# One loading queue or two at the start of a two-graph kernel

**Profile.** The page is one execution under the profiler, slowest core; times in us unless marked ns, Lnnn a source line. Parts: engine busy times, 40 slices in busy tenths (PEclk is TensorE's granted clock), DMA queues, the critical chain, the costliest instruction groups (busy, mean ns, idle before and its releaser), DMA issues.

```text
span 119.6 us, 2336 instructions; the slowest of 8 cores (118.5 to 119.6 us)
## 1 busy us (share of the span) xinstructions
PE 113.1 (95%) x802; PEld 105.3 (88%) x802; DVE 91.0 (76%) x257; ACT 60.6 (51%) x126; POOL 58.2 (49%) x85
## 2 busy tenths in 40 slices
PE   4969999999999999999999999999999999999990
PEld 4959779889999699889999999988898899999980
DVE  0649437899399992799998479998996999398662
ACT  4056753199528140468604685897946964150000
POOL 2305990459309970468955994043530003995000
PEclk9999999999999999999999999999999999999999
DMA  3899999889930000000000000000000000002222
GB/s 100 182 282 305 325 332 341 212 190 311 330 131 1 5 0 0 0 0 5 0 0 3 5 0 0 0 0 0 5 0 0 0 0 0 5 0 80 98 88 88
DMA packets 5371, 10.24 MB, mean 86 GB/s; under 512 B 624, under 2 KB 1904, under 8 KB 5232
## 3 DMA queue, kind: packets, MB, share of 16 engines
q1 hardware_dynamic: 5360, 10.10, 27.9%
HBM read 9.05 MB, written 1.05 MB: 84 GB/s over the span
## 4 chain that ended last, share of the span: by engine, by line
PE 75%; DVE 11%; DMA 5%; issue 3%; ACT 2%; POOL 2%; SPq 1%; POOLq 0%; DVEq 0%
PE ps L633 69%; DMA xs<-in_x 5%; PE ps L732 3%; DVE st_x L978 2%; DVE wide L1120 2%; DVE xs L1093 1%; POOL rs_x L295 1%; PE ps L654 1%; DVE hy_lo L1112 1%; PE ps L785 1%; DVE terms_s L1180 1%; DVE inc L1124 1%; DVE inct L1129 1%; DVE r L1098 1%; PE ps L823 1%
## 5 line engine op out<-in xcount | busy, mean ns | idle before, releaser
L633 PE MATMUL ps<-hy_lo,inc 128*128 128x256 f32 x96 | 22.6, 281 | 1.2 <-DVE hy_lo L1013 1.2
L633 PE MATMUL ps<-hy_hi,inc 128*128 128x258 f32 (+1 forms) x96 | 23.6, 292 | 0.0
L633 PE MATMUL ps<-w_hi,r 128*128 128x256 f32 (+1 forms) x96 | 19.4, 320 | 0.0
L633 PEld LDWEIGHTS ps<-hy_lo,inc 128*128 128x128 f32 x96 | 16.8, 189 | 1.4 <-DVE hy_lo L1013 1.4
L633 PE MATMUL ps<-r,inct 128*128 128x256 f32 x96 | 17.3, 281 | 0.0
L633 PEld LDWEIGHTS ps<-hy_hi,inc 128*128 128x128 f32 x96 | 16.9, 189 | 0.2
L633 PE MATMUL ps<-wk_hi,r 128*128 128x258 f32 (+1 forms) x64 | 16.8, 341 | 0.2 <-DVE r L1098 0.2
L633 PEld LDWEIGHTS ps<-w_hi,r 128*128 128x128 f32 x96 | 14.1, 188 | 1.3
L633 PEld LDWEIGHTS ps<-r,inct 128*128 128x128 f32 x96 | 13.9, 188 | 0.1
L633 PEld LDWEIGHTS ps<-wk_hi,r 128*128 128x128 f32 x64 | 11.1, 188 | 1.7 <-DVE r L1098 0.4
L372 POOL TENSOR_TENSOR r<-y,r 128x256 fp32r<-128x256 f32 x8 | 5.9, 762 | 12.7 <-ACT r L533 12.7
(11 more groups left out here) (114 smaller groups left out, 257.3 us busy)
## 6 DMA issues: line engine op xcount, KB each, us to landing
wide<-in_adj SPq DMA_DIRECT2D x8, 256.0 KB, 7.6
adjt<-in_adj_t SPq DMA_DIRECT2D x4, 512.0 KB, 15.6
rest_row<-in_rest SPq DMA_DIRECT2D x1, 1152.5 KB, 16.1
xs<-in_x SPq DMA_DIRECT2D x4, 256.0 KB, 7.7
y<-in_w_t SPq DMA_DIRECT2D x2, 512.0 KB, 9.5
out_dram<-xs SPq DMA_DIRECT2D x8, 128.0 KB, 1.7
y<-in_wk SPq DMA_DIRECT2D x1, 768.0 KB, 18.5
w_n<-in_w SPq DMA_DIRECT2D x1, 512.0 KB, 17.0
```

Of the source, the lines that this page charges most:

```text
L633: return pe.matmul(dst, stationary, moving, start=first, stop=last, skip_group_check=True)
```

**Old kernel.**

| what | before |
|---|---|
| time, median of 3 runs (122.18, 122.4, 134.1) | 122.4 us |
| the profiled execution's own time | 121.42 us |
| its span (first to last instruction, slowest core) | 119.6 us |
| spans of the eight cores | 118.5 to 119.6 us |
| TensorE busy (matmuls) | 113.1 us, 95% |
| VectorE busy | 91.0 us, 76% |
| ScalarE busy | 60.6 us, 51% |
| chain that ended last: TensorE / VectorE / DMA | 75% / 11% / 5% |
| bytes by DMA, all of SyncE's and the output's in one queue | 10.10 MB, 27.9% of 16 engines |

**Reference program.**

```python
h = jnp.maximum(_layernorm(x, axis=-1), 0.0)
x = x + _L0_gnn_ref(h, adj, W1, b1, gamma, beta, W2, b2)   # hypergraph_conv twice
h = jnp.maximum(_layernorm(x, axis=-1), 0.0)
x = x + _L1_gnn_ref(h, adj, Wv, bv, aw, ab, Wk, bk)        # attention weights times adj

def hypergraph_conv(x, adj, W, b):
    H = (adj != 0).astype(x.dtype)
    w = adj.reshape(N, -1)[:, :C]
    xw = jnp.einsum('ncd,hd->nch', x, W)
    Dn = jnp.einsum('nce,ne->nc', H, w)      # then 1 / Dn where Dn > 0
    Be = H.sum(axis=1)                       # then 1 / Be where Be > 0
    m = Be[:, :, None] * jnp.einsum('nce,nch->neh', H, xw)
    return Dn[:, :, None] * jnp.einsum('nce,neh->nch', H, m) + b
```

**Modification.** Before, SyncE issued the two loads of `x` of graph 0 among the `adj` tiles. Now ScalarE issues the two loads of `x` of graph 0, ahead of its first wait and its first activation, and SyncE begins with the four `adj` tiles of graph 0. What is moved, the buffers, the semaphores and all that follows are as before.

```diff
@@ block.sync
-            load_x(0, 0)
-            load_adj(0, 0)
-            load_x(0, 1)
-            for t in range(1, TI):
+            for t in range(TI):
                 load_adj(0, t)
             sp.dma_start(cols_c[:, :], cols).then_inc(ld_cols, 16)
             sp.dma_start(flat(w1_f), w1_t).then_inc(ld_w1, 16)
@@ block.scalar
         def _(act):
+            for h in range(2):
+                act.dma_start(xs[0][:, 2 * h:2 * h + 2, :].rearrange("p c n -> p (c n)"),
+                              x[0, h]).then_inc(ld_x[0][h], 16)
             act.wait_ge(made_ones, 1)
             act.activation(tables_in[:, :], tables_in[:, :], ACT.Exp)
```

**Estimate beforehand.** The prediction took the second half of x of graph 0 to bound the first nine microseconds, the rest following with the same spacing; 0 to 1.2 us won, likeliest 0.4, gave 122.0 us, range 121.0 to 123.2 us.

**After the run.** Run time went up by 2.0%.

With `x` of graph 0 on ScalarE's queue the kernel takes 124.63 us (median of 4 runs, 124.03 to 124.87); before it took 122.29 us (median of 4 runs, fastest 121.63). The ratio is 1.0197, with a 95% interval of 1.0159 to 1.0234: 2.3 to 2.4 us slower, which is clear of noise, while the interval leaves open whether it is more than 2%. In some executions cores of a die ran at a lower clock for most of the time (134.1 us is such a one), and the ratios leave these out.

A forecast was written before the change was run, and what follows sets the result against it.

The forecast's parts named there:

- What bounds the start: First nine microseconds: the second half of x, landing at 7.42 us, holds up the first low-part product, at 8.90 us.
- The first half of `x` ... should land 0.5 to 0.8 us later: Start: adj tile 0 runs beside this load, on hand at 3.40 us before; first high part moves from 6.09 to about 6.7.
- the hole in the traffic: Transfers at 68 GB/s between 5 and 6 us; if it stays, second half near 7 us, gain 0.4 us or none.
- The gain on the second half: Second half of x issued some 0.5 us earlier; at most 1.2 us won if it lands by about 6.
- The prediction's other side: Start loads: with equal shares the second half of x ends with adj tile 1, 1 us more, 123.4 us; no separate chance.
- ScalarE's issues: Ahead of ScalarE's table load: two issues cost it about 0.8 us, long before its first use at 6.09 us.

**Why the prediction was wrong.**

The main cause of the measured outcome: with both SyncE's and ScalarE's queue filled from 0.7 us on, the first half of `x` is complete only when 0.71 to 0.87 MB have moved on a core, instead of 0.43 to 0.57 MB, and the two cores of each pair (0-1, 2-3, 4-5, 6-7) no longer move the same: by 3.5 us one has 0.30 to 0.35 MB, the other 0.47 to 0.57 MB. The slower core of each pair has too little when its traffic nearly stops at 4 to 5.5 us, and gets its `x` 2.3 to 3.4 us later than before (6.10 to 7.22 us instead of 3.40 to 3.84 us). TensorE, idle meanwhile, then ran at half its clock on three of these cores. The kernel went from 122.29 to 124.63 us, ratio 1.0197. 122.0 us was predicted, with a range of 121.0 to 123.2 us: the direction and the range both missed.

Point by point:

- *What bounds the start.* The prediction took the second half of `x`, landing at 7.42 us, as what the first low-part product waits for, and held that what this stage wins or loses goes to the end once. The second part was right: from the start of the next stage (the products with the transposed incidence) to the end core 5 takes 105.3 us before and 105.2 us after. The first held for cores 0, 2 and 5 of the kernel before and not for the others: on core 7 the chain ran through the first half, on cores 1, 4 and 6 through TensorE's own matmuls from 1.62 us on, and on core 3 through a load of weights. Core 0, from which it was read, had the latest second half of all eight. After the change the chain ran through the first half on the three slowest cores, 0, 5 and 7, and through the second half on the other five.
- *The step that failed: "The first half of x ... should land 0.5 to 0.8 us later".* On cores 1, 3, 4 and 6 it came 0.2 to 0.6 us later, about as said or less. On cores 0, 2, 5 and 7 it came 2.3 to 3.4 us later. The step had been worked out from one core's rows, and took no account of the other seven, of which the slowest sets the time. The prediction also had the hole in the traffic in hand (68 GB/s between 5 and 6 us) and applied it only to the second half. The first half had stood 0.4 to 1.1 us ahead of 4.5 us, where the hole begins on core 0; a delay that keeps it ahead of the hole cost 0.6 us at most, and one that does not, 2.3 us or more.
- *The gain on the second half.* It was to come by 6 us or near 7 us. VectorE took it up later than before on every core, at 7.47 to 9.67 us against 5.77 to 7.44 us. The prediction's other side had named this: the second half would end together with `adj` tile 1, 1 us later, at 123.4 us, which stood outside its own range. With one queue alone, but an `adj` tile ahead of each half of `x`, the kernel took 0.78% (0.44 to 1.12%) longer than before, about 1 us. So the mechanism and its price were right, and it is less than half of the loss; after the change it bounds cores 1, 2, 3, 4 and 6 (119.7 to 121.0 us) and not the three that set the time.
- *The clock.* The prediction had nothing on it. In the slow cores TensorE stood idle for 1.5 to 2.4 us ahead of its first real work, and the granted clock then fell to its lower level, 1.2 GHz (0.50 to 0.52 from 10 to 12 us), for some 3 us. With ten more identity matmuls to fill the time the clock stayed at 1.00, 2.4 GHz, and the ratio was 1.0121 instead of 1.0197: about 0.9 us of the 2.4, though the two intervals overlap a little (from 1.0159 to 1.0172). On the two cores where `x` was as late as ever (6.39 and 7.07 us) the way from `x` to the next stage took 1.06 and 0.85 us less. The length of the idle time alone doesn't decide it: with only the first half of `x` moved to ScalarE, core 2 stood idle for 2.00 us at the same place and kept a mean clock of 0.999.
- *ScalarE's issues.* That they cost its other work nothing was right: its table load moved from 0.72 to 1.64 us, and its first use of data was at 6.7 us or later on every core.

That it is the second queue at work, and not ScalarE's queue, is shown from two sides. With the queues exchanged, so that `x` went by SyncE's, it was as uneven (3.88 to 4.02 us on four cores, 5.40 to 6.03 us on the others; ratio 1.0143). With ScalarE's queue kept and the `adj` tiles held until the first half had landed, all eight cores had it by 3.17 to 3.70 us. With one queue and the order that two evenly served queues would give, the cores of a pair were at most 0.73 us apart. In the five kernels with two queues 19 of the 20 pairs were 1.2 to 3.2 us apart and one 0.51 us, and by 3.5 us the two cores of a pair differed by 0.12 to 0.26 MB, against 0.01 to 0.15 MB in the three kernels with one queue. Which share of the 2.4 us is the order and which the uneven pairs isn't separated exactly: the order alone cost 0.78%, the full change with its clock kept up 1.21% (0.70 to 1.72%), and the difference between these two isn't clear of noise.

The Trainium skill bears on two of these steps. In "DMA: Bandwidth & Descriptors", section "Issuing engines are not separate DMA queues", it says that transfers started by different engines run on the same 16 DMA engines and interleave, and that issuing from several engines saves only the time to issue, usually small. The trace agrees that nothing is gained (the moved issues take 0.4 us each), but measured here there was also a price: 1.97% over the kernel before, against 0.78% for the same order in one queue; the measurement decides. In "HBM Reference", section "Specifications (TRN2)", it says that two cores share the bandwidth of a memory domain. The pairs seen here fit that. An even split is what it gives as the rule with both cores streaming; in the first microseconds the trace shows 337 against 233 GB/s.

Why two queues make a pair uneven, and what nearly stops the traffic between 4 and 6 us, was not settled. That the two cores of a pair compete for a common memory is argued from the pattern, not shown by taking one of them away.

**What to carry to other kernels.**

A second issuing queue isn't a second transport: before moving a load there, ask which transfers it will now run level with, and whether the first one needed can bear it. Look at every core of the kernel before and after, not at one, since the slowest core sets the time, and a loss like this one shows first in the spread: 1.1 us between the eight cores before, 3.2 us after. Count the bytes that must move before the first needed load is complete, here 0.5 MB before and 0.8 MB after. A load that lands shortly ahead of a stop in the traffic has a cliff behind it, and an engine left idle by such a delay may pay again in its clock.

**What the runs showed of the hardware that was not expected.**

- The traffic of most cores nearly stops once, for 0.5 to 1 us at about 4 to 6 us: 47 GB/s on core 0 before and 4 GB/s on core 0 after, each between 4.5 and 5.5 us. In the profiles of all eight kernels 52 of the 64 cores have a half microsecond with at most 74 GB/s between 3.5 and 6.5 us, and the other 12 one with 78 to 127 GB/s. It came with one queue and with two; its cause is open.
- With two queues at work one core of each pair was ahead by 0.5 to 3.2 us in its first load (by 1.2 us or more in 19 of 20 pairs), with one queue by at most 0.73 us. Which of the two it was changed from kernel to kernel (cores 1, 3, 4, 6 were early after the change, cores 0, 2, 5, 7 with the queues exchanged).
- In the kernel after the change early and late cores needed about the same bytes before their first 256 KB load was complete, 0.71 to 0.87 MB; the time at which it landed, 4.0 to 7.2 us, followed from when these had moved.
- The granted clock fell to a mean of 0.52 from 10 to 12 us on core 5, after a stretch from 8 to 10 us in which TensorE was busy for 0.63 us, and stayed at 1.00 on core 7 of the kernel with more identity matmuls, busy for 0.74 us in the same stretch but for all of 6 to 8 us:

```profile
6.00:8.00 2.00, 1.41 (x10) 1.22 (x8) 1.19 (x6) 0.00 (x0) 0.04 (x1) 1.00 1.04 278
8.00:10.00 2.00, 0.63 (x4) 0.42 (x4) 1.76 (x8) 0.59 (x2) 1.18 (x2) 1.00 0.95 312
10.00:12.00 2.00, 1.93 (x9) 1.97 (x10) 1.96 (x6) 1.19 (x3) 1.67 (x3) 0.52 0.89 301
12.00:14.00 2.00, 2.00 (x13) 2.00 (x12) 1.34 (x4) 1.22 (x4) 0.40 (x3) 0.62 1.00 292
```

These are the windows of core 5 after the change (the clock is the third number from the end).
